# FFN weight, statistics and norm chains split into steps of the order; decay exponents at four places of a step

## What was changed

The FFN passes become items for load (`f1l`, `f2l`), ScalarE round (`f2a`), VectorE clip (`f2b`) and ScalarE write (`f2c`), each with its own place. The statistics of a step become `pk`, `p1` to `p5`, `pm`, `ct`, `cl` over units 9 to 13, alternately in the middle and at the end of a unit; the pieces are stored at the end of unit 12, before at the end of unit 9. The norm's last multiplication and its store become an item `on` behind `ss`. The norm of chunk 3 moves to the head of the next step. The decay exponents E of chunks 0 and 1 stand right behind it, those of chunks 2 and 3 right behind the norm of chunk 0. The rows for E are loaded earlier, those of chunk 3 by a load of their own.

```diff
+MID = {10: "p1", 11: "p3", 12: "p5", 13: "ct"}
+END = {9: "pk", 10: "p2", 11: "p4", 12: "pm", 13: "cl"}
...
+            if u in MID:
+                dense.append((0.3 if u == 13 else 0.0, (MID[u], s)))
+            f = i - 12 * 16
+            if 4 <= s < 12 and u % 2 == 0:
+                dense.append((0.0, ("f1l", (s - 4) * 8 + u // 2)))
+            if 0 <= f < 128 and u % 2:
+                dense.append((0.0, ("f2a", f // 2)))
+            if 2 <= f <= 128 and u % 2 == 0:
+                dense.append((0.0, ("f2c", f // 2 - 1)))
             dense.append((1.05, ("pj", i, 2)))
             dense.append((1.05, ("pj", i, 3)))
...
-            if u == 9:
-                dense.append((0.0, ("pk", s)))
-                dense.append((0.0, ("pm", s)))
-            if u == 13:
-                dense.append((0.3, ("ct", s)))
+            if u in END:
+                dense.append((0.0, (END[u], s)))
             if 4 <= s < 12 and u % 2 == 1:
                 dense.append((0.0, ("f1", (s - 4) * 8 + u // 2)))
...
-            if 12 <= s < 20 and u % 2 == 1:
-                dense.append((0.0, ("f2", (s - 12) * 8 + u // 2)))
+            if 0 <= f < 128:
+                dense.append((0.0, ("f2b", f // 2) if u % 2 else ("f2l", f // 2)))
+            if f == 128:
+                dense.append((0.0, ("f2s",)))
...
-            L += [(t, ("kt", s, c)), (t + 0.012, ("E", s, c)), (t + 0.024, ("gram", s, c))]
+            L += [(t, ("kt", s, c)), ((0.003, 0.004, 0.186, 0.187)[c], ("E", s, c)), (t + 0.03, ("gram", s, c))]
...
-            t0, t1 = ((0.05, 0.50), (0.11, 0.56), (0.52, 0.95), (0.58, 0.99))[c]
+            t0, t1 = ((0.06, 0.50), (0.11, 0.56), (0.52, 0.95), (0.58, 0.99))[c]
...
-        L = [(0.94, ("rl", s + 2))] if s + 2 < NS else []
+        L = [(0.88, ("rl", s + 2))] if s + 2 < NS else []
+        if s >= 1:
+            L += [(0.002, ("ss", s - 1, 3)), (0.03, ("on", s - 1, 3))]
+            if s + 1 < NS:
+                L.append((0.03, ("rl3", s + 1)))
...
-                  (t + 0.125, ("S", s, c)), (t + 0.185, ("ss", s, c))]
+                  (t + 0.125, ("S", s, c))]
+            if c < 3 or s == NS - 1:
+                L += [(t + 0.185, ("ss", s, c)), (t + 0.215, ("on", s, c))]
```

More of the change, by code:

```diff
@@ L155, in emit @@
         k = it[0]
-        if k in ("mask", "dec", "rl"):
+        if k in ("mask", "dec", "rl", "rl3", "on"):
             out.append(it)
@@ L183, in schedule @@
     finish(0)
-    out.append(("rl", 0))
+    out += [("rl", 0), ("rl3", 0)]
     run(front(0))
@@ L190, in schedule @@
                 owed[0] = 9.0
-                out.append(("rl", 1))
+                out += [("rl", 1), ("rl3", 1)]
             run(serial(s) + front(s + 1))
@@ L335, in stage_a @@
     s_as = [sem("rows_ld0"), sem("rows_ld1")]
+    s_as3 = [sem("last_rows_ld0"), sem("last_rows_ld1")]
     s_of = sem("of_st")
@@ L454, in sync_fn @@
                 w.wait_ge(s_mps, 16 * (s + 1))
-                w.wait_ge(s_mm["ss"], 4 * (s - 1))
+                w.wait_ge(s_mm["ss"], 4 * (s - 1) - 1)
                 w.wait_ge(s_lE, 16 * 3)
@@ L459, in sync_fn @@
                                 in_=mp_s[s, j, :, :].rearrange("(c h) t -> h c t", h=4)).then_inc(s_as[s % 2], 16)
[L460 to L463, removed]
+                e.dma_start(out=indb[12:19, (s % 2) * D:(s % 2) * D + 1536],
+                            in_=mp_s[s, 3:10, 0:12, :].rearrange("j p t -> j (p t)")).then_inc(s_as[s % 2], 16)
+            elif k == "rl3":
+                s = it[1]
+                w.wait_ge(s_mps, 16 * (s + 1))
+                w.wait_ge(s_mm["ss"], 4 * (s - 1))
+                e.dma_start(out=indb[12:19, (s % 2) * D + 1536:(s % 2 + 1) * D],
+                            in_=mp_s[s, 3:10, 12:16, :].rearrange("j p t -> j (p t)")).then_inc(s_as3[s % 2], 16)
+            elif k == "on":
+                _, s, c = it
                 w.wait_ge(s_on, 4 * s + c + 1)
@@ L466, in sync_fn @@
                             in_=ofst[:, :]).then_inc(s_of, 16)
-            elif k == "f1":
+            elif k == "f1l":
                 b = it[1]
@@ L471, in sync_fn @@
                             in_=ffn_t[:, b * 512:(b + 1) * 512]).then_inc(s_fl, 16)
-            elif k == "f2":
+            elif k == "f2l":
                 b = it[1]
@@ L479, in sync_fn @@
                     tern_store(b - 1)
-                if b == 63:
-                    tern_store(63)
+            elif k == "f2s":
+                tern_store(63)
             elif k == "wo":
@@ L652, in tensor_fn @@
                 w.wait_ge(s_as[s % 2], 64 * (s // 2 + 1))
+                if c == 3:
+                    w.wait_ge(s_as3[s % 2], 16 * (s // 2 + 1))
                 e.matmul(ps[:, :], lST[:, (s % 2) * 512 + c * 128:(s % 2) * 512 + (c + 1) * 128],
@@ L812, in scalar_fn @@
                 e.activation(lnkq, pS[0:16, 0:256], AF.Ln, bias=L2EPS).then_inc(s_lkq, 1)
-            elif k == "pm":
+            elif k == "p2":
                 s = it[1]
@@ L819, in scalar_fn @@
                 e.activation(ee, ee, AF.Exp, bias=LNEE).then_inc(s_em, 1)
-            elif k == "f2":
+            elif k == "f2a":
                 b = it[1]
@@ L824, in scalar_fn @@
                 e.activation(fw[:, :], fw[:, :], AF.Copy, bias=MAGIC, scale=alpha_t[:, 1:2]).then_inc(s_fr, 1)
+            elif k == "f2c":
+                b = it[1]
                 w.wait_ge(s_fk, b + 1)
@@ L902, in vector_fn @@
                     e.tensor_scalar(lsl, ga1, -1.0, LN2, op.mult, op.add).then_inc(s_gg, 1)
-            elif k == "pm":
+            elif k == "p1":
                 s = it[1]
@@ L919, in vector_fn @@
                 e.drain().then_inc(s_m4, 1)
+            elif k == "p3":
+                s = it[1]
                 w.wait_ge(s_mps, 16 * s)
@@ L926, in vector_fn @@
                 e.tensor_scalar(dgs[:, :], ident_f[0:16, 0:16], egs[:, 0:1], None, op.mult)
+            elif k == "p4":
                 e.drain()
@@ L936, in vector_fn @@
                 e.tensor_copy(piece(9), ee)
+            elif k == "p5":
                 e.drain()
@@ L943, in vector_fn @@
                 e.drain().then_inc(s_mp, 1)
-            elif k == "ct":
+            elif k == "cl":
                 s = it[1]
@@ L963, in vector_fn @@
                 e.drain().then_inc(s_fal, 1)
-            elif k == "f2":
+            elif k == "f2b":
                 b = it[1]
@@ L1046, in vector_fn @@
                 e.tensor_tensor(state(S_sb, s), pA[u[0]][:, :], state(S_sb, s), op.add).then_inc(s_ev[k], 1)
-            elif k == "ss":
-                _, s, c, u = it
+            elif k == "on":
+                _, s, c = it
                 G = 4 * s + c
```

## The program it belongs to

```python
qkv = hidden_states @ W_qkv;  ab = hidden_states @ W_ab
a, bb, gate = jnp.split(ab, [HV, 2 * HV], axis=-1)
qkv = silu(causal_depthwise_conv(qkv, conv_w))          # 4 taps
beta = sigmoid(bb) * 2.0
g = -jnp.exp(A_log) * softplus(a + dt_bias)
q = l2norm(q) * DK ** (-0.5);  k = l2norm(k)
o = gated_delta_rule(q, k, v, g, beta)                  # 16 heads of 128, 4096 positions
o = o * silu(gate)
o = o * rsqrt(mean(o * o, axis=-1, keepdims=True) + EPS) * o_norm_w
x = layernorm(x + o.reshape(b, t, VAL_DIM) @ W_o)
alpha = maximum(mean(abs(weight)), eps)                  # over the whole 2048 x 2048 weight
q_w = clip(round(weight / alpha), -1, 1) * alpha
q_x = clip(round(x / scale), -128, 127) * scale          # scale: row maximum / 127
x = layernorm(x + einsum('bsi,oi->bso', q_x, q_w) + bias)
```

## Where the time went without the edit

| | before |
|---|---|
| time, median of 3 runs | 5014.41 us (5012.59 to 5018.65) |
| the profiled execution's own time | 5017.75 us |
| span of its slowest core | 5016.2 us |
| TensorE (PE) matmul busy | 4387.5 us, 87% |
| VectorE (DVE) busy | 2395.9 us, 48% |
| ScalarE (ACT) busy | 2613.0 us, 52% |
| GpSimd (POOL) busy | 1132.5 us, 23% |
| mean granted TensorE clock | 0.947 |

### Its profile

How to read it: one execution, slowest core, us unless ns; L and a number is a source line. 1 busy time by engine, 2 the same in 40 slices (tenths; PEclk the granted TensorE clock), 3 DMA queues, 4 the chain that set the end, 5 groups by cost and what they waited for, 6 DMA issues and landing times. The chain is left out here.

```text
span 5016.2 us, 88389 instructions; the slowest of 8 cores (4983.5 to 5016.2 us)
## 1 busy us (share of the span) xinstructions
PE 4387.5 (87%) x28674; PEld 2307.9 (46%) x28674; DVE 2395.9 (48%) x5007; ACT 2613.0 (52%) x4487; POOL 1132.5 (23%) x1241
## 2 busy tenths in 40 slices
PE   7988988888887787778789899999989769999998
PEld 3544444444444443444445455444545434444444
DVE  2555554455444444444445555545555634444443
ACT  2455555555555555555556556556655434444443
POOL 2222222222222122222222222222322111111111
PEclk9999999999999998899899999999999879999999
DMA  9546555555554554555555557555555232222221
GB/s 153 101 93 112 111 107 100 109 107 107 101 103 103 102 109 91 104 106 102 105 110 105 99 105 122 102 102 101 99 96 92 87 132 93 84 98 92 96 93 68
DMA packets 212168, 514.49 MB, mean 103 GB/s; under 512 B 33541, under 2 KB 109976, under 8 KB 202384
## 3 DMA queue, kind: packets, MB, share of 16 engines
q0 software_dynamic: 83920, 294.19, 35.9%
q1 hardware_dynamic: 127808, 214.66, 13.7%
HBM read 736.03 MB, written 75.24 MB: 162 GB/s over the span
## 5 line engine op out<-in xcount | busy, mean ns | idle before, releaser
L591 PE MATMUL pD<-wo_sb 128*128 128x512 bf16 x8192 | 2084.2, 391 | 180.1 <-ACT vgb L770 121.9
L591 PEld LDWEIGHTS pD<-wo_sb 128*128 128x128 bf16 x8192 | 756.3, 100 | 961.5 <-issue 318.7
L1016 DVE TENSOR_TENSOR txz<-pA,txz 128x512 bf16<-128x512 f32 x1024 | 650.7, 684 | 242.5 <-PE pA L697 240.7
L759 ACT ACTIVATE xp<-pA 128x512 bf16<-128x512 f32 x896 | 510.8, 594 | 211.9 <-PE pA L690 166.6
L504 POOL DMA_DIRECT2D wo_sb<-w_t x512 | 294.7, 577 | 1055.3 <-PE pD L591 991.5
L533 POOL TENSOR_TENSOR wo_sb<-kqb 128x512 bf16<-128x512 bf16 x256 | 264.5, 1033 | 960.6 <-ACT kqb L770 902.0
L1141 PE MATMUL psA<-wo_sb,ofsb 128*128 128x512 bf16 x2048 | 455.2, 381 | 9.0 <-DMA ofsb<-of_s 9.0
L1164 PE MATMUL psB<-tern_sb,qxT 128*128 128x512 bf16 x2048 | 449.4, 380 | 5.8 <-DVE qxT L1258 5.8
L697 PE MATMUL pA<-txz,xp 128*128 128x256 bf16 x2048 | 335.6, 275 | 103.9 <-ACT xp L759 85.2
L770 ACT ACT_TABLE_LOAD x258 | 331.0, 1283 | 138.1 <-PE pD L606 112.6
L1052 DVE SCALAR_TENSOR_TENSOR ofst<-og,wnorm,rsb 128x512 bf16<-128x512 bf16 x128 | 108.2, 846 | 518.4 <-ACT rsb L860 518.4
(11 more groups left out here) (170 smaller groups left out, 5694.0 us busy)
## 6 DMA issues: line engine op xcount, KB each, us to landing
wo_sb<-w_t POOLq DMA_DIRECT2D x512, 512.0 KB, 5.9
wo_sb<-dg_s SPq DMA_DIRECT2D x336, 128.0 KB, 3.5
fw<-ffn_t SPq DMA_DIRECT2D x128, 256.0 KB, 3.7
xin<-x SPq DMA_DIRECT2D x32, 1024.0 KB, 5.0
y<-yb SPq DMA_DIRECT2D x32, 1024.0 KB, 4.7
wo_sb<-xT POOLq DMA_DIRECT2D x32, 512.0 KB, 12.6
of_s<-ofst SPq DMA_DIRECT2D x128, 128.0 KB, 2.7
ofsb<-of_s SPq DMA_DIRECT2D x32, 512.0 KB, 5.5
```

The source lines that it names most:

```text
L591: mm = e.matmul(pD[i % 2][:, :], wq[:, wl + kt * 128: wl + (kt + 1) * 128], xf[:, sl + kt * T1: sl + (kt + 1) * T1], start=kt == 0, stop=k ...
L759: return e.activation(dst, src, AF.Copy, bias=0.0, scale=1.0)
L1016: e.tensor_tensor(v[:, 2 * j:2 * j + 2, 0:2, :], pA[u[0]][:, :].rearrange("p (h z t) -> p h z t", h=2, z=2), v[:, 2 * j:2 * j + 2, 0:3:2, ...
```

## Timing with the edit

Change in run time: -9.4%.

The changed kernel takes 4546.57 us (median of 4 runs), the kernel before 5016.53 us beside it. The ratio is 0.9064 with a 95% interval of 0.9044 to 0.9085, which is about 469 us of 5014.4 us. The forecast was 4760 us, in a range of 4650 to 4890 us, so the gain was nearly twice the 255 us that were forecast. Executions in which the cores of a die ran at a lower clock throughout are left out of every ratio.

What follows compares the result with a forecast made beforehand. TensorE was taken to set the first stage's pace, standing still when in-order ScalarE or VectorE release buffers late. Gains of 150 (FFN), 60 (statistics) and 45 us (exponents, norm) sum to 255 us: 4760 us predicted, between 4650 and 4890 us.

Steps and rivals of the forecast that it cites:

- FFN term: In stretches with FFN weight work, some 240 us over the rate without it; earlier block loads were to save 150 us.
- Statistics term: Splitting the statistics chain removes ScalarE's wait for VectorE that delays unit evictions, 120 us of TensorE; 60 us taken.
- The pair of table loads that the split costs: Splitting the statistics costs another pair of table loads a step, as logarithm and exponentials no longer stand together.
- Exponents and norm: Four of eight exponent excursions a step go, about 280 us of ScalarE, mostly slack; with VectorE freed from the norm, 45 us.
- The clock: Granted clock read as 0.93 and 0.90 in the two FFN stretches against 0.98 without FFN work, beside the matmul rates.
- The rival: Pieces stored three units later delay next step's row loads; TensorE waits 10 us in 31 steps, 310 us; slower: chance 0.05.

## Looking back

### Why the prediction was right in its direction and wrong in its size

The main cause of the 469 us: three chains of work, the FFN weight, the statistics and the norm with its exponents, held in-order engines at waits on which TensorE's next buffer depended, and no one chain dominates. The prediction priced the three at 150, 60 and 45 us, 255 us in all. Put alone into the kernel before, their splits gained 178, 194 and 160 us. The statistics and the norm with the exponents together gained 355 us, and the FFN split on top of them 114 us. TensorE's idle time fell from 629 to 286 us, and its time in the same matmuls by another 130 us.

- **FFN term, 150 us: right in size.** It was estimated from the rate of matmuls in the FFN stretches, some 240 us over the quiet rate, of which 150 us were taken because the work itself stays. The stretches were cut roughly: the one read as the first pass, 1000 to 1750 us, holds 270 us of the second, which ran from 1480 to 2572 us. The split measured 178 us alone and 114 us on top of the rest. The waits did not vanish: ScalarE still waits 65 us for the block after the change, of 145.
- **Statistics term, 60 us: the step that failed most.** It took one wait of TensorE, 120 us for the silu of the value and gate units, once a step, and halved it since part of it lies in the FFN stretches. With that split alone the kernel became 194 us faster. Half of this wait was about right: it fell by 68 us, and by 61 us with the FFN split alone, so each of the two splits takes some half of it. What failed is that it was the only wait counted. The same trace had two more: VectorE, standing at the logarithm (62 us, up to 9.3 us at a time), delivered two tiles of the recurrent work late, the masked matrix and the operand `Rb`, and TensorE lost 49 and 47 us there; with the split alone these are 4 and 18 us. TensorE's time in the same matmuls fell too, by 32 us or more. Cutting only the round trips between the two engines, with the pieces still made in one run, gained 178 us.
- **The pair of table loads that the split costs:** right that it is cheap. ScalarE's busy time rose by 79 us with the statistics split alone, and the kernel was still 194 us faster.
- **Exponents and norm, 45 us: too small by more than three times.** The forecast called most of 280 us of table loads slack and had no term for a wait of TensorE. With norm and exponents alone 160 us were gained: TensorE's idle time fell by 114 us and its time in the matmuls by 56 us. Its wait for the silu of the q and k units, 54 us before, which the sum leaves out, fell to 33 us with the norm's split and move alone (some 67 us gained, two runs) and to 6 us with the exponents at four places too (some 90 us more, with 154 fewer loads of 1.283 us, 198 us of ScalarE). About a third of the 90 us only takes back what the norm's move had cost: TensorE's wait for the exponents was 11 us before, 45 us with the norm moved, 8 us with both. How much of the rest the loads are, and so how wrong "slack" was, stays open.
- **The clock had no term of its own.** The prediction read 0.93 and 0.90 against 0.98 in the FFN stretches and left it within their rate; the stretch without FFN work went from 0.98 to 1.00 and the whole from 0.947 to 0.982. The 130 us of shorter matmul time are over a quarter of the 473 us between the spans. In the kernel before, the granted clock was 1.00 until TensorE stopped for 11.75 us at unit 9 of a step in the second pass; it fell within the stop to 0.50, and was still 0.50 in the next 5 us of work: a long wait is paid once as idle time and again after it. The Trainium skill says this under "TensorE: Matmul & The Clock Gate", section "HAM oscillation — how this bites in real kernels": gaps in TensorE's work drop it to the lower clock, and the first work after the gap runs there. The trace agrees: two matmuls of a projection took 1.01 us after the stop, at 0.50, and 0.59 us just ahead of it, at 1.00.
- **The rival, row loads that arrive late at each head of a step:** did not come. TensorE's wait for those rows was 35 us before and 24 us after, in two waits, 17 us of it in one.

### What to carry to other kernels

Where engines walk one merged list in order, an item that loads, waits, computes and is answered by another engine should be cut at every hand-over, with other work of each engine between; cutting the two round trips of the statistics alone was worth 178 us of 5014, though ScalarE got 64 more table loads to do. To size such a cut, add up all waits that have the stalled engine behind them, of every tile and not only the largest row, and add what the clock loses after each long stop; parts that touch the same wait share its gain (the FFN split gave 178 us alone, 114 us as the last one in). An engine that is half idle is not thereby off the path: ScalarE was busy 52% of the time, and TensorE still lost 122 and 54 us at two silus that ScalarE delivered late.

### What the runs showed of the hardware that was not expected

A change of ScalarE's function table cost only the load. One such change in ScalarE's timeline of the kernel before:

```profile
1057.16 0.63 ACT L860 ACTIVATE rsb<-rsb 128x512 f32<-128x512 f32 x1
1057.81 1.28 ACT L770 ACT_TABLE_LOAD   x1
1059.11 1.09 ACT L770 ACTIVATE vgb<-pD 128x512 bf16<-128x512 f32 x2
```

The exponent ends at 1057.79, the load takes 1.28 us and the silu starts at 1059.11: 1.32 us from work to work. Over some 70 changes from 1000 to 2000 us of this trace with no wait at them it was 1.30 to 1.38 us. The Trainium skill, "ScalarE: Activation LUTs", section "What ACT_TABLE_LOAD costs", gives about 1283 ns for the load, which the traces show to the nanosecond, and about 1380 ns of drain on top. The rows here show no such drain; the measurement decides. The same page's section "Table sets: the hidden batching unit" says that logarithm and exponent share one set, and that calls should be grouped by set. The trace agrees: the norm's exponent and, after the change, the decay exponents that follow it run without a load of their own (8 loads left of 114 over the whole run).
